# A graph network's edge passes: every source row gathered by DMA in three of four passes

**Profile.** The page is one execution under the profiler, slowest core; times in us unless marked ns, Lnnn a source line. Parts: engine busy times, 40 slices in busy tenths (PEclk is TensorE's granted clock), DMA queues, the critical chain, the costliest instruction groups (busy, mean ns, idle before and its releaser), DMA issues.

```text
span 10226.6 us, 166743 instructions
## 1 busy us (share of the span) xinstructions
PE 7277.6 (71%) x47814; PEld 5097.4 (50%) x47814; DVE 5613.1 (55%) x10584; ACT 1811.2 (18%) x4749; POOL 5970.1 (58%) x5797
## 2 busy tenths in 40 slices
PE   3888577777777467777777577777776577777775
PEld 3777455555555345555555344444444344444443
DVE  9998655555555554444444455555555355555554
ACT  0777322222222100000000100000000100000000
POOL 1343566666666556666566466666665566666665
PEclk9999788888888688898898788888888788888887
DMA  5100133333333222222222222222222222222222
GB/s 224 75 15 16 43 92 95 93 94 92 94 94 91 64 54 63 64 65 64 63 65 64 79 65 65 64 65 65 64 64 62 87 64 64 65 65 65 65 65 59
DMA packets 696071, 734.81 MB, mean 72 GB/s; under 512 B 344180, under 2 KB 407028, under 8 KB 693109
## 3 DMA queue, kind: packets, MB, share of 16 engines
q1 hardware_dynamic: 396198, 327.23, 10.9%
q0 software_dynamic: 185600, 197.76, 10.5%
q10 hardware_dynamic: 114198, 208.88, 5.5%
HBM read 428.29 MB, written 305.03 MB: 72 GB/s over the span
## 4 chain that ended last, share of the span: by engine, by line
PE 37%; another core or an unknown queue 31%; issue 13%; DVE 11%; ACT 4%; ACTq 2%; DVEq 1%; POOL 1%; DMA 0%; POOLq 0%; SPq 0%
PE ps L1858 19%; PE ps L1890 5%; PE ps L1922 2%; PE ps L1876 2%; DVE picked_nodes L1344 2%; PE ps L1746 2%; PE ps L1713 2%; PE ps L1718 1%; DVE scn L1464 1%; ACTq L923 1%; ACT dmp L917 1%; DVE shared L1438 1%; DVE oh L1122 1%; PE ps L1950 1%
## 5 line engine op out<-in xcount | busy, mean ns | idle before, releaser
L819 POOL DMA_INDIRECT gat<-typed_table,idx x2738 | 2727.1, 996 | 1593.1 <-issue 695.6
L819 POOL DMA_INDIRECT gat<-node_table,idx x2640 | 2599.7, 985 | 1706.2 <-issue 797.4
L1858 PE MATMUL ps<-big 128*128 128x320 bf16 x14700 | 2598.7, 333 | 326.6 <-issue 184.6
L1858 PEld LDWEIGHTS ps<-big 128*128 128x128 bf16 x14700 | 1569.1, 108 | 1140.3 <-issue 342.6
L1858 PE MATMUL ps<-shared,big 128*128 128x320 bf16 x11760 | 1907.6, 326 | 51.0 <-DVE big L1331 50.4
L1464 DVE TENSOR_TENSOR_SCAN scn<-flags,scn,ps 128x256 f32<-128x256 bf16 x1176 | 872.5, 742 | 1364.5 <-remote 1148.2
L1858 PEld LDWEIGHTS ps<-shared,big 128*128 128x128 bf16 x11760 | 1267.0, 108 | 630.7 <-issue 53.9
L1890 PE MATMUL ps<-wz,big 128*128 128x512 f32 x784 | 650.1, 923 | 1027.0 <-ACT big L881 993.6
L1344 DVE SCALAR_TENSOR_TENSOR picked_nodes<-node_ids,nodes_in_groups,ps 128x320 f32<-128x320 f32 x882 | 477.3, 541 | 1627.5 <-remote 955.9
L1922 PE MATMUL ps<-ident,gat 128*128 128x128 f32 x3136 | 705.4, 310 | 746.7 <-issue 357.8
L917 ACT COPY dmp<-ps 128x256 f32<-128x256 f32 x1568 | 580.6, 370 | 3524.9 <-PE ps L1876 1702.7
(11 more groups left out here) (307 smaller groups left out, 7237.7 us busy)
## 6 DMA issues: line engine op xcount, KB each, us to landing
scan_rows<-dmp ACTq DMA_DIRECT2D x784, 256.0 KB
flags<-keep_and_type_rows SPq DMA_DIRECT2D x784, 128.0 KB
spread_table<-tsl SPq DMA_DIRECT2D x101, 576.0 KB
shared<-spread_table SPq DMA_DIRECT2D x196, 288.0 KB
group_rows<-node_group_rows SPq DMA_DIRECT2D x392, 128.0 KB
gat<-typed_table,idx POOLq DMA_INDIRECT x2738
gat<-node_table,idx POOLq DMA_INDIRECT x2640
typed_table<-shared SPq DMA_DIRECT2D x20, 1280.0 KB
```

The lines of the kernel that those rows point to most:

```text
L819: nc.gpsimd.indirect_dma_start(gat[:, k, g // ST, g % ST, :], None, table[:, :], bass.IndirectOffsetOnAxis(ap=idx[:, k, g:g + 1], axis=0)) ...
L1858: last = nc.tensor.matmul(product_bank(q, n), by[:, half(q, n), a, :], rows[:, t, a, :, :].rearrange("p d b -> p (d b)"), start=a == 0 and ...
```

**Old kernel.**

| | us |
|---|---|
| timed, median of 2 (8696.93 to 8706.03) | 8701.48 |
| span of the profiled execution | 10226.6 |
| GpSimd (POOL) busy | 5970.1 (58%) |
| TensorE (PE) busy | 7277.6 (71%) |
| VectorE (DVE) busy | 5613.1 (55%) |
| row gathers from the two tables, 5378 of them | 2727.1 + 2599.7 |
| matmuls of the products, 26460 of them | 2598.7 + 1907.6 |

**Reference program.**

```python
# layer 1: MLP on edges, maximum over the edges of a target ("MLP pass", q = 1)
h = jnp.concatenate([x[dst], x[src] - x[dst]], axis=-1)
h = relu(relu(h @ W1 + b1) @ W2 + b2)
out = segment_max(h, dst)
# layer 2: weighted mean ("weighted pass", q = 2)
neigh_sum = segment_sum(feat[src] * weight[:, None], dst)
# layer 3, twice: one matrix per edge type, 8 types ("typed passes", q = 3, 4)
m = c[:, 0:1] * (x[src] @ basis[0]) + ...        # c = comp[edge_type], 4 bases
agg = segment_sum(m * inv_deg[:, None], dst)
```

**Change tried.** Three of the four lists in `BY_PRODUCT` become empty, so that in the MLP pass and both typed passes all four groups of each superchunk are gathered. The code that makes masks, products, picks, type choices and splits for these passes is then no longer emitted, as are the loads of node groups. Two calls of `split_rows` that fed the MLP pass go, and one wait of VectorE on the write of the node groups takes the place of a wait of the DMA queue, so that `scn` isn't overwritten early. The weighted pass is as before.

```diff
-BY_PRODUCT = {1: (0, 2, 4, 6), 2: (0, 1, 2, 4, 5, 6), 3: (1, 3, 5, 7), 4: (1, 3, 5, 7)}
+BY_PRODUCT = {1: (), 2: (0, 1, 2, 4, 5, 6), 3: (), 4: ()}
@@ edge_pass of VectorE
                         pick_nodes(q, s, 0, s)
+                if q == MLP:
+                    dve.wait_ge(s_grd, 16)
                 link(v.memset(scn[:, 1, SH - 1:SH], 0.0))
@@ node layers ahead of the MLP pass
-                if t > 1:
-                    split_rows(ws, group(t - 2))
                 if t > 0:
                     product("ea", t - 1, ...)
@@
                     centre(group(t))
-            split_rows(ws, group(NG - 1)).then_inc(s_x3p, 1)
```

**Predicted.** The prediction took GpSimd's gather issue to pace the timed run: 8701 + 740 us for 585 added gathers - 70 us of stalls given back = 9370, taken as 9340 us; range 8960 to 9460.

**Effect.** Change in run time: +6.0%.

The changed kernel takes 9225.7 us (9223.74 to 9227.67, two runs) against 8701.5 before: ratio 1.0595, 95% interval 1.0578 to 1.0613.

The account below looks back on a forecast made before the run.

Parts of the forecast that it names:

- 2 us waits after every seven gathers: GpSimd in the typed passes: still about 2 us after each burst of seven gathers when profiled; not believed in the timed run.
- The price of a gather: GpSimd in the MLP and typed passes: 585 added gathers lie on the path, 585 x 1.265 = 740 us.
- The further 30 us: Whole kernel: 9340 taken in place of 9370 us, since a gather may be slightly shorter unprofiled.
- The work taken away: MLP and typed passes: 588 product groups, masks, picks and type choices lie beside the path; most of 70 us stalls returns.
- the passes' starts: Starts of passes: little comes back; typed passes start gathering when the table has landed, in both kernels.
- The 70 us: Timed run of the kernel before: only about 70 us of stalls fit beside the 8630 us counted for GpSimd.
- a sum of 8630 us: GpSimd alone, kernel before: time to first row gather, row gathers, end-row gathers, waits between passes and tail make 8630 us.
- 6800 us for 5378 row gathers: GpSimd, kernel before: 5378 gathers at 1.26 to 1.27 us, with the lengthened ones, are 6800 us.
- 1217 us ahead of the first gather: GpSimd, kernel before: its first row gather starts at 1217 us.
- 325 us of waits between the passes: GpSimd between passes: some 325 us, among them 65 for the weighted pass's first transpose and 121 for the typed tables.
- the profiler lengthens the product-heavy stream of TensorE: TensorE's products: mostly these are lengthened by profiling, with the profile at 10226.6 us and the timed run at 8701.5.
- The way to the other side: Rival: profiler stretches gathers too, 1.07 us each timed; whole kernel 8000 us; faster by over 2% given 0.10.

**Why the prediction was right in side and range, and which step of it was off.**

**What bounds the time.** The prediction said that the timed run is paced by GpSimd's issue of gathers, and that the 2 us waits after every seven gathers, seen in the trace of the kernel before (the first trace), are not in it. Shown. The main cause of the slowdown is the 585 gathers that the change adds on GpSimd, which was already issuing them back to back wherever a trace is as long as its time. With these groups neither gathered nor made by products the kernel took 8500.2 us, ratio 0.9758, against 1.0595 for the changed kernel, so the added gathers cost 728 us, 1.245 us each. In the changed kernel's trace GpSimd issues one every 1.26 us through whole typed passes, and its wait ahead of nearly all of them is the 0.30 us of issue.

**The price of a gather.** Said: 1.265 us, 740 in all. Measured: 1.245 us, 728 in all (the intervals of the two ratios leave some 20 us either way). Right. The further 30 us that the prediction took off for shorter gathers came to 12.

**The work taken away.** This is the step that was mis-sized. The prediction said that masks, picks and type choices lie beside the path, that the passes' starts give little, and that some 70 us of stalls come back. What came back is 211 us: without the products and without the gathers that replace them the ratio is 0.9758, so the kernel before pays 0.0242 of its time for its products. The 728 us for the added gathers less these 211 are the slowdown. Hardly any of the 211 us was stalls. VectorE's masks lie beside the path as instructions, but they lengthen the gathers on it: with the 588 masks alone added to the changed kernel the time rose by 139 us, the gathers' busy time by 140 us, and their idle time by 1 us.

In the typed passes with products, traced in the kernel in which only the MLP pass was changed, the gathers take 2775.2 / 2738 = 1.014 us on average against 2987.4 / 3128 = 0.955 in the changed kernel, which is 160 us for 2738 gathers; the idle time between them is the same 0.305 us. Most of it goes with masks (119 us in gathers that end 0.8 us after a mask's end), some 37 us with the splitting of the table at the starts, where single gathers take up to 8.49 us. The prediction reckoned the starts as equal since the gathers begin at once in both kernels; they begin, and then wait for VectorE. In the MLP pass, traced in the kernel in which only the typed passes were changed, the same reckoning gives 1352.89 / 1369 - 1511.64 / 1564 = 0.022 us, 30 us for 1369 gathers, and the pass starts 9 us later (1192.3 against 1183.6). 160 + 30 + 9 = 199 us of 211 are placed; the rest isn't. The times alone divide it alike: with only the typed passes changed 390 x 1.245 - 306 = 180 us came back, with only the MLP pass changed 195 x 1.245 - 218 = 25 us.

**The 70 us.** They were the remainder of a sum of 8630 us for GpSimd in the kernel before, and that this sum came so near to 8701 is luck in part. It had 6800 us for 5378 row gathers. In the traces that are as long as their times the passes with products take 1770 us (MLP), 1723 (weighted), 1807 and 1802 (typed), 7100 us together or 1.32 us for each gather. Against that it had 1217 us ahead of the first gather, where it is 1192, and 325 us of waits between the passes, many of them stretched with the trace: the wait for the weighted pass's first transpose is 20 us in the changed kernel's trace and not 65, the two for the typed table are 59 and not 121.

**The reading of the first trace.** That its stalls are no part of the timed run is borne out: in the kernel with only the MLP pass changed, the trace is as long as the time (8893.2 and 8891.1 us), and its fourth pass takes 1803 us with products, not 2103. That the profiler lengthens the product-heavy stream of TensorE, which the prediction gave as the reason, is not borne out by any other kernel: with the products' matmuls put back alone, 46488 matmuls in all where the kernel before has 47814, the traced span is 9249.7 us and the time 9240.3. Why the first trace is 1525 us too long stays open. Two things set it apart: only in it do engines wait for events that the trace can't name (1021 us of GpSimd's time ahead of row gathers), and its mean granted clock is 0.846, where 14 timed executions of the same kernel had 0.908 to 0.923. Whether these are cause or effect no run shows.

**The way to the other side.** The rival was that the profiler stretches gathers with everything else, 1.07 us each in the timed run, and 8000 us after. It fell: the changed kernel takes 9226 us, an added gather costs 1.245 us of time, and a gather has the same 0.95 us and the same 0.30 us of issue in the stretched trace and in the others. A second one, not in the prediction, that the low clock of TensorE (0.50 to 0.51 granted in the three changed passes, against 0.91 to 0.95 with products in the traces that are as long as their times) costs the time, fell as well: with the products' matmuls back, the clock was 0.84 to 0.89, the typed passes had the same 1.26 us from gather to gather, and the time was the same, ratio 1.0607 against 1.0595.

**Where it acts.** The two changed parts add up: typed passes alone 1.0352, MLP pass alone 1.0251, both 1.0595.

**What to carry to other kernels.**

When a traced execution is much longer than the timed one, count the instructions of each engine at their shortest spacing: the engine whose count times spacing comes nearest to filling the timed run is the first candidate for the bound, whatever waits the trace shows, and a kernel that leaves out a known number of its instructions tests it. Work moved onto the bounding engine cost its full price here, though the engine looked idle for much of the trace (58% busy). Work taken from another engine gave back only what it did to the bounding engine, and that has to be looked for in the mean duration of that engine's instructions, not only in its waits: gathers on GpSimd got longer by VectorE's casts and two-input instructions. The price of one such instruction is no constant, as it depends on how it meets the gathers: with masks alone added, the 196 of the MLP pass lengthened its gathers by 66 us, and with their products and picks the same pass paid 30 us.

**What the runs showed of the hardware that was not expected.**

- A gather's issue on GpSimd, 0.95 us when undisturbed, took up to 8.49 us while VectorE split a table, and ended 0.12 us after VectorE's cast. Masks of 0.80 us, 16-bit with two inputs in SBUF, made it 1.40 and 1.58 us when it began inside one, and it ended 0.82 us after the mask; averaged over the 588 masks that were added, they cost 0.24 us each.
- The same unchanged weighted pass took 2098 us in one trace and 1723 us in another, at a granted clock of 0.88 and 0.94. The longer one belongs to the kernel before, of which all 16 timed executions, on more than one chip, lie between 8665 and 8730 us.
- TensorE ran three of four passes at the lower of its two clock levels (0.50 to 0.51 granted). With its matmuls put back the clock rose to 0.84 to 0.89, and a gather of a typed pass still came every 1.26 us. At the lower level the engine was busy for 27% of a typed pass (524 of 1973 us).
